# Values product of an attention unit moved behind the next unit's second fills

## The edit

TensorE: the values product (`values`) of the unit before is issued behind the second fills instead of between the first fills and the turn; the last unit of the last group keeps its place. VectorE: the division follows the maxima, and `turn_lo` follows the shift. ScalarE: `turn_out` stands between the first and the second fills instead of behind the exponential. `ends(it, u)` is true for the last unit of the last group alone.

```diff
@@ ScalarE, iteration
                     for name in it.slots[0][u]:
                         do_fill(it, name)
+                    if not (isinstance(g, int) and g == 0 and u < 2):
+                        turn_out(g * UG + (u - 1), (u - 2) % UG % 2, (u - 2) % UG // 2)
...
                     for name in it.slots[1][u]:
                         do_fill(it, name)
-                    last_unit = it is FINAL and u == UG - 1
-                    if last_unit:
+                    if ends(it, u):
                         turn_out(g * UG + u, (u - 1) % UG % 2, (u - 1) % UG // 2)
...
-                    first = isinstance(g, int) and g == 0 and u == 0
-                    if not first and not last_unit:
-                        pu = (u - 1) % UG
-                        turn_out(g * UG + u, pu % 2, pu // 2)
@@ VectorE, iteration
                         .then_inc(max_done, 1)
-                    if not (isinstance(g, int) and g == 0 and u < 2):
-                        turn_lo(g * UG + (u - 1), u % 2, (u - 2) % UG // 2)
+                    turned = not (isinstance(g, int) and g == 0 and u < 2)
+                    if turned:
+                        out_norm(g * UG + (u - 1))
                     next_x(it, u)
                     for name in it.slots[0][u]:
                         do_fill(it, name)
...
                     last.then_inc(shift_done, 1)
-                    if not (isinstance(g, int) and g == 0 and u == 0):
+                    if turned:
+                        turn_lo(g * UG + (u - 1), u % 2, (u - 2) % UG // 2)
+                    if ends(it, u):
                         out_norm(g * UG + u)
@@ TensorE, iteration
                     for name in it.slots[0][u]:
                         do_fill(it, name)
-                    first = isinstance(g, int) and g == 0 and u == 0
-                    pu = (u - 1) % UG
-                    if not first:
+
+                    def values():
+                        if isinstance(g, int) and g == 0 and u == 0:
+                            return
                         if u in (1, UG // 2 + 1):
-
                             name = f"v{u // (UG // 2)}"
                             pe.wait_ge(bank_drained[it.bank(name)], it.drained(name))
-                        probs_v(g * UG + u, pu % 2, pu // 2)
-
+                        probs_v(g * UG + u, (u - 1) % UG % 2, (u - 1) % UG // 2)
+
+                    if ends(it, u):
+                        values()
                     pe.wait_ge(max_done, g * UG + (u + 1))
                     tr(turn[:, 0:P], top[:].rearrange("p r n -> p (r n)"), ident[:]).then_inc(max_turned, 1)
                     for name in it.slots[1][u]:
                         do_fill(it, name)
+                    if not ends(it, u):
+                        values()
                     pe.wait_ge(shift_done, g * UG + (u + 1))
```

More of the change, by code:

```diff
@@ L156, in times_routed, with ends @@
         return it.g + (1 if name in ("X0", "T0") or it is AFTER else 0)
+    def ends(it, u):
+        return it is FINAL and u == UG - 1
     def run_groups(iteration):
```

## The computation

```python
x = x + xattn(layernorm(x), ctx, ctx)     # 32 batches, 64 tokens, 512 channels
x = x + ffn(layernorm(x))                 # 512x512 product plus a routed low-rank term
# in xattn, with 16 heads, 8 dims and 4 channels m per head:
qh, kh, vh = proj(q) , proj(k), proj(v)   # each followed by a 4x4 mix of the channels
scores  = einsum('bhqdm,bhkdm->bhqkm', qh, kh) / sqrt(dk)
weights = softmax(scores, axis=3)
out     = einsum('bhqkm,bhkdm->bhqdm', weights, vh) @ Wo.T + bo
```

## The kernel as it stood

| | |
|---|---|
| time, median of 3 (lowest to highest) | 538.14 us (536.99 to 539.67) |
| the profiled execution's own time, and its span | 538.49 us, 536.7 us |
| busy TensorE (PE), share of the span | 494.5 us, 92% |
| busy VectorE (DVE) | 406.4 us, 76% |
| busy ScalarE (ACT) | 239.1 us, 45% |
| busy GpSimd (POOL) | 143.5 us, 27% |
| granted TensorE clock, mean | 0.99 of full speed |

### Its profile

How to read it: one execution, slowest core, us unless ns; L and a number is a source line. 1 busy time by engine, 2 the same in 40 slices (tenths; PEclk the granted TensorE clock), 3 DMA queues, 4 the chain that set the end, 5 groups by cost and what they waited for, 6 DMA issues and landing times.

```text
span 536.7 us, 16028 instructions
## 1 busy us (share of the span) xinstructions
PE 494.5 (92%) x7018; PEld 432.1 (81%) x7018; DVE 406.4 (76%) x946; ACT 239.1 (45%) x515; POOL 143.5 (27%) x126
## 2 busy tenths in 40 slices
PE   4998797999999999999999999999999999967876
PEld 4986686788987889788987988788987998757755
DVE  4668858987788877887788777887788786877753
ACT  1553555446433663356325563266433653343311
POOL 1168204051231504070323303070404223040010
PEclk9999999999999999999999999999999999989997
DMA  7901200020010200020011101020010001000011
GB/s 245 333 4 41 79 2 2 2 80 2 1 42 4 79 1 11 32 81 2 1 42 41 42 2 40 1 81 2 2 42 2 3 1 42 1 1 2 2 40 39
DMA packets 12636, 19.77 MB, mean 37 GB/s; under 512 B 3540, under 2 KB 3540, under 8 KB 12568
## 3 DMA queue, kind: packets, MB, share of 16 engines
q1 hardware_dynamic: 9344, 12.47, 6.9%
q10 hardware_dynamic: 3224, 6.29, 3.4%
HBM read 14.57 MB, written 4.19 MB: 35 GB/s over the span
## 4 chain that ended last, share of the span: by engine, by line
PE 77%; DVE 17%; ACT 3%; issue 1%; DMA 1%; DVEq 0%; ACTq 0%
PE fill L1075 42%; PE s_exp L1270 9%; PE o_ps L1207 5%; PE o_ps L1214 4%; PE s_exp L1267 3%; DVE v_blk L800 3%; PE fill L1167 3%; DVE rden L927 2%; PE s_max L1231 2%; PE turn L1247 2%; DVE top L995 2%; DVE shift L1009 2%; PE s_max L1068 1%; DVE oT_lo L763 1%; DVE actT_lo L763 1%
## 5 line engine op out<-in xcount | busy, mean ns | idle before, releaser
L668 ACT ACTIVATE prob<-s_exp 128x1024 f32<-128x1024 f32 x64 | 65.9, 1030 | 166.5 <-PE s_exp L1270 166.5
L427 POOL TENSOR_TENSOR k_top<-qk,chan_mask 128x1024 fp32r<-128x1024 f32 x31 | 58.7, 1894 | 177.8 <-ACT qk L545 139.4
L995 DVE TENSOR_REDUCE top<-s_max 128x16 f32<-128x1024 f32 x64 | 77.7, 1214 | 17.0 <-PE s_max L1231 16.8
L1270 PE MATMUL s_exp<-qk_masked 64*128 64x128 f32 x1024 | 72.2, 281 | 0.0
L480 POOL TENSOR_TENSOR x_y<-x_y,bf_row 128x512 f32<-128x512 f32 x16 | 20.5, 1282 | 172.2 <-DVE x_y L877 137.1
L1270 PEld LDWEIGHTS s_exp<-qk_masked 64*128 64x128 f32 x1024 | 63.2, 190 | 0.0
L927 DVE RECIPROCAL rden<-o_ps 128x128 f32<-128x128 f32 x64 | 61.3, 958 | 1.9
L616 ACT ACTIVATE qk_masked<-qk,chan_mask 128x256 f32<-128x256 f32 x124 | 55.8, 502 | 0.0
L545 ACT ACTIVATE qk<-fill,bqk 128x256 f32<-128x256 f32 x64 | 28.6, 471 | 59.3 <-PE fill L1075 59.3
L1005 DVE TENSOR_SCALAR shift<-turn 128x128 bf16<-128x128 f32 x64 | 18.4, 288 | 39.9 <-PE turn L1247 39.6
L1207 PE MATMUL o_ps<-prob,ones 128*32 128x128 f32 x1024 | 41.2, 279 | 1.0 <-ACT prob L668 0.9
(11 more groups left out here) (183 smaller groups left out, 1247.5 us busy)
## 6 DMA issues: line engine op xcount, KB each, us to landing
c_in<-in_ctx_dram SPq DMA_DIRECT2D x7, 512.0 KB, 3.6
x_in<-in_x_dram SPq DMA_DIRECT2D x7, 512.0 KB, 3.6
out_dram<-x_y SPq DMA_DIRECT2D x7, 512.0 KB, 2.8
qk<-in_L_xattn_Wk_dram ACTq DMA_DIRECT2D x1, 1024.0 KB, 6.1
qk_masked<-in_L_xattn_Wq_dram ACTq DMA_DIRECT2D x1, 1024.0 KB, 9.9
v_blk<-in_L_xattn_Wv_dram ACTq DMA_DIRECT2D x1, 1024.0 KB, 14.0
hT_xbo<-in_L_xattn_Wo_dram ACTq DMA_DIRECT2D x1, 1024.0 KB, 16.4
x_y<-in_L_ffn_W_dram ACTq DMA_DIRECT2D x1, 1024.0 KB, 19.6
```

Of the source, the lines that this page charges most:

```text
L427: nc.gpsimd.tensor_tensor(k_top[b % 2][:], k_sb[par][:, :, toks].unsqueeze(2).broadcast_to([P, KC, M, S]), chan_mask[:].unsqueeze(1).unsqu ...
L668: nc.scalar.activation(prob[:].rearrange("p a b c n -> p (a b c n)"), s_exp[:].rearrange("p a b c n -> p (a b c n)"), ACT.Exp, scale=SCALE)\
L995: nc.vector.tensor_reduce(top[:, :, 0:2 * M], s_max[:].rearrange("p r k m s -> p r (k m) s"), AX.X, ALU.max)\
L1270: last = mm(s_exp[:, r, kbl, mp, :], k_chan[b % 2][rows, kb, 2 * mp:2 * mp + 2].rearrange("p m s -> p (m s)"), q_par[b % 2][rows, kb].rear ...
```

## Expected

The prediction took TensorE, 92% busy, to bound the kernel. It summed 538 + 17 (usual groups) + 3 (first group) - 3.5 (turn's shape) - 3 (shift waits) = 551 us, range 541 to 558 us.

## On the chip

Slower: a run takes 4.4% more time than it did.

| | before | after |
|---|---|---|
| median time | 538.71 us (4 runs) | 562.19 us (559.98 to 564.95, 4 runs) |
| ratio after/before | | 1.0445, 95% interval 1.0416 to 1.0474 |
| profiled execution: time, span | 538.49 us, 536.7 us | 564.95 us, 563.1 us |
| granted TensorE clock, mean | 0.990 | 0.970 |

A forecast was written before the change was run, and what follows sets the result against it.

The forecast's parts named there:

- the gain of 3 us for the covered shift waits: TensorE: the moved values product covers the wait for the shift, 11.3 us in 8 waits; 3 us credited.
- the units 4 and 6 that should stay even: Units 4 and 6 of a group: no time gained or lost by the change.
- 2.8 us for each of the six usual groups, 17 us: Units 1 and 2: 1.02 us of product uncovered and about 0.4 us later eviction in each; 17 us lost.
- each eviction 0.4 us later: VectorE, units 1 and 2: the division replaces o's low part ahead of the evictions, about 0.4 us more in each.
- The first group's 3 us: First group: about 3 us lost, as its unit 2 was taken to have the same pair of fills.
- The credit for the shape of the turn, 3.5 us: Turn with the tile shape of the fills around it: about 0.1 us gained in each of 64 units, 3.5 us likely.

The follow-up runs named there:

- both edits in all groups: The changed kernel with the values product put back in unit 1 and the division of unit 2 moved behind its first fills' evictions, in every group: 551.39 us.

## Review

### Why the prediction had the direction and missed the size

The direction and the main mechanism were right: slower, because a second fill waits until a bank is drained and the values product no longer fills that wait. The size was not: 551 us (541 to 558) forecast, 562.19 us measured, so the forecast loss of 13 us was about half of the measured 23.5 us. The steps that failed are the gain of 3 us for the covered shift waits, the units 4 and 6 that should stay even, and the clock, which the sum put at nothing without a reason. The measured pieces below are from the profiled executions, which differ by 26.4 us.

- **The main cause.** TensorE's fills take two banks in turn, so that a fill has to wait until the fill two places earlier is drained. In each of six usual groups the time grows in unit 1 (9.41 to 10.66 us), where the fill o1 waits for v1's eviction, and in unit 2 (6.40 to 7.93 us), where x1 waits for c1's; the two waits sum to 9.1 and 8.7 us. Putting the product back in unit 1 alone shortened that unit to 9.62 us; moving the division behind the evictions in unit 2 alone shortened that one to 7.10 us. Both together brought a usual group from 62.0 us (63.5 us at the lower clock) to 60.1 us, against 59.3 us before, and the kernel to 551.39 us. So unit 1 is paid mostly by the product's place and unit 2 by both: there the late division gave 0.83 us back with the product late, and with the product early again in all units, the division staying early, unit 2 was 0.61 us shorter, 7.32 us.
- **"2.8 us for each of the six usual groups, 17 us": held, in both of its terms.** Units 1 and 2 grew by 1.25 and 1.53 us, 2.78 us together. The division was to make each eviction 0.4 us later, and they came 0.24 and 0.49 us later; what is left, 1.01 and 1.04 us, is the product's 1.02 us.
- **The first group's 3 us: 3.2 us came, by luck.** Its unit 2 does not have the same pair of fills (k0 stands behind c0 and c1), and the wait for c's low part there grew only from 1.2 to 2.1 us. Its units 1 and 2 grew by 5.1 us, but they ran at a clock of 0.83 and 0.70 where they had 1.00, and TensorE was busy 3.7 us longer there with as many matmul records; unit 4 and the stretch ahead of the first exponential came 1.2 and 0.8 us shorter. With the product back in unit 1 and the division late in unit 2 of all groups, and the clock at 1.00, these two units took 15.6 us, less than the 15.8 us before the change.
- **"Units 4 and 6 should stay even": failed.** They grew by 0.26 and 0.59 us, 5.1 us in six groups, by the same mechanism with ScalarE as the one that drains: the fill h1 waits 0.4 us for q1's eviction and f0 waits 0.5 us for k3's. I had looked for bank waits on VectorE alone. With the product early in all units both waits were gone and unit 4 took 6.90 us, as before the change; unit 6 was longer there for another wait, that of the product for the division. Unit 5, where the product now runs while h1 is evicted, gave 0.54 us back, 3.2 us in six groups.
- **The credit for the shape of the turn, 3.5 us: the sign was right.** The turn (the transposition of the maxima) takes 0.11 us of the chain between fills, where it took 0.26 us behind the values product, and units 0, 3 and 7 are 0.14 to 0.15 us shorter. That is 0.43 us for each usual group, 2.6 us for the six. In units 1 and 2 nothing of it shows, as TensorE waits there anyway. The Trainium skill, "TensorEngine Tiling (Array Packing)", section "Key Properties", says that a change of tiling mode drains TensorE. The 0.15 us by which the turn got shorter once its neighbours were untiled fills agrees with it.
- **The credit for the shift waits, 3 us: failed, and this is the largest miss.** The waits of TensorE for the shift did fall, from 11.3 to 4.5 us, but where they were long, in the last group, VectorE carries the chain, and the division ahead of the shift lengthens it. From that group to the end the waits only changed their names: for the shift 6.2 to 1.7 us, for o's low part 2.6 to 4.8 us, and a new one of the product for the division of 2.5 us. The last group grew from 60.6 to 66.4 us, and 1.5 us came back behind the last exponential: 4.2 us lost where I credited 3. About 1.6 us of the loss are idle time of TensorE; for the other 2.7 us it was busy longer with as many matmul records, at a lower clock. One part of it is the last unit, where the product kept its early place and waited 1.6 us for the division: in two runs that differ in this alone (both with the product back in unit 1 and the division late in unit 2 of all other groups) it took 8.61 us with that exception, at a clock of 0.80, and 6.11 us without, at 1.00.
- **The clock was not in the sum.** The granted clock fell from 0.990 to 0.970 in the mean. Two usual groups lost another 1.5 us each, 3.0 us, because TensorE fell from 2.4 to 1.2 GHz after a stretch in which it mostly waited, and the last two units ran at 0.82 and 0.79, where they had 1.00 before. The Trainium skill, "TensorE: Matmul & The Clock Gate", section "What's actually happening", says that the gate has two states and is set by how busy TensorE has been. The stretch that ran at 0.50 right behind two microseconds with 0.33 and 0.20 us of work agrees.

What stays open: why the same stall lowers the clock in groups 1 and 3 and not in the other four. With the product back in unit 1 and the division late in unit 2 of all groups but the last, and the product behind the second fills in the very last unit too, the kernel took 548.77 us against 539.04 us before the change. In its profiled execution, whose span is 10.2 us longer, the six usual groups are 4.9 us of that, at a clock of 1.00; the last group is 4.6 us and the first 0.9 us, with units in both at a clock of 0.59 to 0.81, and how much of these two the clock is stays open.

### What to carry to other kernels

Before a piece of work is moved to cover one wait, list what it covers where it stands: for each fill behind it, whose bank it needs and which engine drains that, on VectorE and ScalarE alike. An order of two engines around a single buffer is one decision: with the division early and the product in its old place the kernel took 580.09 us, 18 us more than with both moved, as the product waited 44.6 us for the division. On an engine that is 92% busy, ask of each new wait also what it may cost in clock: here two of six like stalls cost 1.5 us more each.

### What the runs showed of the hardware that was not expected

A stall of 1.5 us can cost as much again. With the same 105 matmul records in unit 2 of the changed kernel, TensorE was busy 7.64 us in one group (clock 0.82) and 6.14 us in another (clock 1.00). Which groups were hit there differed between kernels, with one profiled execution of each: groups 1 and 3 in the changed one, 1, 2 and 5 with the product back in unit 1, and none of the six in the runs with the division late in unit 2, even in that which kept the wait of 1.5 us in unit 1. With the product early in all units it was unit 5 of groups 3 and 4 that took 1.5 us longer. Even with both waits short the mean clock moved from execution to execution, and the time with it: with both edits in all groups one took 547.85 us at 0.981 and another 551.73 us at 0.972.
